# Attention keeps one 128-key tile of scores per head instead of two, and GpSimd masks the part that belongs to the query's own tile

## The chip, the cores and the metric

The kernel runs on one core of a Trainium2 chip. The metric is the time of one execution on the device, in microseconds (us). The engines are named as the profile names them: PE is TensorE (PEld its weight loads), DVE is VectorE, ACT is ScalarE, POOL is GpSimd, SP is SyncE, which issues the DMAs.

## What is computed

Two residual layers: a Mamba-2 block, a feed-forward net with 4-bit weights, sliding-window attention, and a ternary linear layer, each between layer norms. The change touches the attention alone:

```python
q = (x @ wq).reshape(B, S, N_Q_HEADS, HEAD_DIM)      # B 2, S 512, 32 query heads, 8 key heads, 128 wide
k = (x @ wk).reshape(B, S, N_KV_HEADS, HEAD_DIM)
v = (x @ wv).reshape(B, S, N_KV_HEADS, HEAD_DIM)
q = _rope(q, pos)
k = _rope(k, pos)
qg = q.reshape(B, S, N_KV_HEADS, G, HEAD_DIM)
scores = jnp.einsum('bqhgd,bshd->bhgqs', qg, k) * sm_scale
allowed = (j <= i) & (j > i - SLIDING_WINDOW)        # SLIDING_WINDOW 128
scores = jnp.where(allowed[None, None, None], scores, neg)
attn = jax.nn.softmax(scores, axis=-1)
out = jnp.einsum('bhgqs,bshd->bqhgd', attn, v).reshape(B, S, N_Q_HEADS * HEAD_DIM)
return out @ wo
```

With a window of 128 and tiles of 128 tokens, query row i of a tile sees keys 0 to i of its own tile and keys i+1 to 127 of the tile before. The two allowed parts are triangles that together fill one 128x128 square.

## The kernel before

The attention is a loop over 64 steps, `s` from 0 to 63. A step is one key head `j = s // 8` (a head group: one key head with its four query heads) and one tile of 128 tokens `t = s % 8`. The tiles 0 to 3 are the first sequence, 4 to 7 the second, so at `t % 4 == 0` there is no tile before: a one-tile step. The other 48 are two-tile steps. No scheduler decides anything: each engine runs its own program in the order in which it is written, and the engines meet at semaphores. Each engine's loop does at step s work for several steps at once:

- PE: `scores(s + 1)`; the first projection of the heads ahead (`item`); `turn(s)`, which transposes the probabilities, 128x128 each; `weigh(s - 1)`, probabilities times values, into the bank `pvb`; a second projection; `output(s - 2)`, the product with the weights `woh` and `wol` of this head group.
- DVE: `add(s - 3)`, `rest(s - 2)`, `largest(s + 1)` (mask, row maximum, its negative `nb`), `rope`, `inverse(s + 1)`, `low_probs(s)`.
- ACT: `high(s - 2)`; splitting weights for later (`own_high`, and at t = 2 `out_high`, which makes the high part `woh` of the output weights); `copy_values`; `exponential(s + 1)`; `move(s)`; `normalise(s + 1)`.
- POOL: `rope_add`; `own_low`, the low parts `wl` of the projection weights; at t = 2 the four low parts `wol` of the output weights. `output` of the group's first tile (s - 2 = 8j) stands in the very same step t = 2, and waits for `wo_low` one head at a time.

Every product is taken in three passes over parts of full and reduced precision (`product`, L92 to L94): high by high, high by low, low by high. So the probabilities exist as `ph` (made by `move`) and `pl` (made by `low_probs`, semaphore `p_low`).

Of the kernel before, what the change touches and what calls it, by code (L numbers as in the profile page):

```python
# [20 lines left out]
F32R = mybir.dt.float32r  # L21
# [1409 lines left out]
def second_half(k, n1, parts, x, out):  # L1431
# [51 lines left out]
    with ExitStack() as ctx:  # L1483
# [14 lines left out]
        vl = sb("vl", [P, NT, HD], F32R)  # L1498
        vT = sb("vT", [P, S])
        sc = sb("sc", [P, 2, QG, 2 * P])  # L1500
# [30 lines left out]
    (wqk_in, wo_in, table_in, proj, vt_mm, vt_moved, v_turned, v_moved, cosd, sind, roped, sc_mm, masked, maxed, nb_s, exp_s,  # L1531
     rec_s, norm_s, p_turned, p_moved, pv_mm, o_moved, o_low, out_mm, acc_s, wq_high, wq_low, wo_high, wo_low, v_low,
     p_low) = map(k.sem, (
         "wqk_in", "wo_head_in", "rope_in", "qk_projected", "v_done", "v_copied", "v_turned", "v_moved", "cos_done", "sin_done",
         "roped", "score_done", "score_masked", "score_max", "max_scaled", "score_exp", "sum_inverse",
         "prob_normed", "prob_turned", "prob_moved", "pv_done", "o_moved", "o_low",
         "wo_done", "attn_added", "wqk_high", "wqk_low", "wo_high", "wo_low", "v_low", "prob_low"))
# [81 lines left out]
    def ahead_items(s):  # L1619

        return (s + 1) // BT_ + 1, ((0,), (1, 2), (3, 4), (VT, VV))[(s + 1) % BT_]

    def emit(block, acc_done):
# [137 lines left out]
        def _(pool):  # L1761
# [158 lines left out]
        def _(pe):  # L1920
            def project(u, h):
# [9 lines left out]
                if h >= 2:  # L1931
                    pe.wait_ge(sind, 2 * (OWN * u + h - 1))
# [113 lines left out]
        def _(dve):  # L2046
            HF = HD // 2

            def rope(u, h):
# [6 lines left out]
                dve.tensor_tensor(ra[:, r % 2, :], src, cos[:, :], ALU.mult).then_inc(cosd, 1)  # L2056

                dve.tensor_tensor(rb[0:HF, r % 2, :], src[HF:HD], sin[HF:HD, :], ALU.mult).then_inc(sind, 1)
                dve.tensor_tensor(rb[HF:HD, r % 2, :], src[0:HF], sin[0:HF, :], ALU.mult).then_inc(sind, 1)  # L2059

            def low_values(u):

                if u >= HALVES:
# [4 lines left out]
                                  plain(vh[:, b * BT_:(b + 1) * BT_, :]), ALU.subtract).then_inc(v_low, 1)  # L2068

            def low_probs(s):  # L2070

                dve.wait_ge(p_moved, s + 1)
                for kt in range(first_tile(s), 2):
                    last = dve.tensor_tensor(flat(pl[:, kt, :, :]), turn_bank[kt], plain(flat(ph[:, kt, :, :])), ALU.subtract)
                last.then_inc(p_low, 1)

            def largest(s):

                w, s2 = keys(s), s % 2
                dve.wait_ge(sc_mm, s + 1)  # L2080
                if s >= 2:
                    dve.wait_ge(p_turned, s - 1)
                dve.tensor_tensor(sc[:, s2, :, w], score_bank[:, :, w],
                                  window[:, w].unsqueeze(1).broadcast_to([P, QG, w.stop - w.start]),
                                  ALU.add).then_inc(masked, 1)
                dve.wait_ge(masked, s + 1)
                dve.tensor_reduce(mx[:, s2, :], sc[:, s2, :, w], AX.X, ALU.max).then_inc(maxed, 1)
                dve.wait_ge(maxed, s + 1)
                dve.tensor_scalar(nb[:, s2, :], mx[:, s2, :], -SCALE, None, ALU.mult).then_inc(nb_s, 1)  # L2089

            def inverse(s):
# [3 lines left out]
                dve.reciprocal(rc[:, s2, :], sm[:, s2, :]).then_inc(rec_s, 1)  # L2095
# [144 lines left out]
        def _(act):  # L2240
# [255 lines left out]
```

## Time and profile before

| | |
|---|---|
| median of 3 runs | 2692.08 us (2688.4 to 2696.08) |
| the profiled execution | 2692.45 us, of which 2690.7 us from first to last instruction |
| PE busy, share of the span | 95% |
| DVE, ACT, POOL busy | 74%, 65%, 43% |
| granted PE clock, mean | 0.988 of 2.4 GHz |
| attention | about 1970 to 2660 us |

The busy shares are means over all stages. PE's durations overlap, since matmuls are pipelined, so what one costs is the distance from its start to the next one's start.

### The profile page before, as it was taken

Reading aid. Unit: us, or ns where it says so; the run is one execution under the profiler, and the core shown is the slowest. Engines: PE = TensorE matmul, PEld = TensorE weight load, DVE = VectorE, ACT = ScalarE, POOL = GpSimd, SP = SyncE. Lnnn points to the kernel's source line nnn. Section 1 sums busy time; section 2 is a strip of 40 time slices with the busy share of each in tenths; the row PEclk is TensorE's granted clock in tenths of the full one; section 3 lists DMA queues with packets and bytes.
Section 4 is the critical chain, followed back from the end, with each engine's and each line's share of the span. In section 5 each row is a group of like instructions: output and inputs, shape, how many; then the busy total and the mean of one; then the engine's idle time right before and its main releaser. Section 6 shows DMA issues by size and latency. Waiting matters only on the chain.

```text
span 2690.7 us, 37993 instructions
## 1 busy us (share of the span) xinstructions
PE 2558.1 (95%) x13359; PEld 2050.6 (76%) x13359; DVE 1988.1 (74%) x2824; ACT 1735.9 (65%) x3515; POOL 1163.6 (43%) x795
## 2 busy tenths in 40 slices
PE   6999999999999999999999997899999999999996
PEld 5687777787777787787787785688778888888874
DVE  4777877877877877877877879644477777777777
ACT  4767667667667667667667667897355555555553
POOL 2645645645646645645645653100432233322312
PEclk9999999999999999999999998999999999999998
DMA  5334334334334334334334333442100111001000
GB/s 168 110 110 137 99 111 137 102 111 136 104 111 132 105 113 134 104 112 137 102 112 136 104 118 98 133 118 71 73 33 8 40 40 40 19 22 40 16 1 32
DMA packets 168908, 244.08 MB, mean 91 GB/s; under 512 B 47632, under 2 KB 115344, under 8 KB 158352
## 3 DMA queue, kind: packets, MB, share of 16 engines
q1 hardware_dynamic: 168720, 241.65, 28.8%
q8 instruction: 109, 1.79, 0.3%
q14 instruction: 79, 0.65, 0.1%
HBM read 236.36 MB, written 5.24 MB: 90 GB/s over the span
## 4 chain that ended last, share of the span: by engine, by line
PE 76%; DVE 12%; issue 4%; POOL 4%; ACT 2%; DMA 0%; SPq 0%; DVEq 0%; POOLq 0%; ACTq 0%
PE mb L92 12%; PE mb L94 11%; PE mb L93 11%; PE bank L92 8%; PE bank L94 8%; PE bank L93 8%; PE pair L1960 3%; PE mb L589 3%; PE mb L601 3%; PE mb L611 2%; DVE tmp L954 2%; POOL uT L874 2%; DVE hs L982 2%; PE bank L1971 2%; PE mb L469 1%
## 5 line engine op out<-in xcount | busy, mean ns | idle before, releaser
L852 POOL TENSOR_TENSOR in_wl<-ring,in_wh 128x512 fp32r<-128x512 f32 x288 | 424.5, 1475 | 581.9 <-ACT in_wh L643 580.8
L92 PE MATMUL mb<-xh,in_wh 128*128 128x512 f32 x1152 | 479.6, 416 | 3.3 <-POOL in_wl L852 1.5
L954 DVE SCALAR_TENSOR_TENSOR tmp<-mb,cw,tmp 128x511 f32<-128x511 f32 (+2 forms) x480 | 357.3, 747 | 138.4 <-ACT tmp L767 126.5
L94 PE MATMUL mb<-xh,in_wl 128*128 128x512 f32 x1152 | 456.7, 396 | 0.0
L93 PE MATMUL mb<-xl,in_wh 128*128 128x512 f32 x1152 | 456.6, 396 | 0.0
L653 ACT ACTIVATE mix<-mix,msmall 128x128 f32<-128x128 f32 x1024 | 306.2, 388 | 48.3 <-DMA mix<-row_decays 48.3
L767 ACT ACTIVATE tmp<-mb,cw 128x512 f32<-128x512 f32 x160 | 124.6, 779 | 274.1 <-PE mb L94 274.1
L1786 POOL TENSOR_TENSOR qk<-ra,rb 128x512 f32<-128x512 f32 x80 | 102.9, 1286 | 448.3 <-DVE rb L2059 448.3
L92 PEld LDWEIGHTS mb<-xh,in_wh 128*128 128x128 f32 x1152 | 218.3, 189 | 57.2 <-issue 14.5
L94 PEld LDWEIGHTS mb<-xh,in_wl 128*128 128x128 f32 x1152 | 217.4, 189 | 52.1
L93 PEld LDWEIGHTS mb<-xl,in_wh 128*128 128x128 f32 x1152 | 218.1, 189 | 47.0 <-issue 4.1
L2281 ACT ACTIVATE sc<-sc,nb 128x256 f32<-128x256 f32 (+1 forms) x256 | 120.1, 471 | 140.5 <-DVE nb L2089 140.5
L92 PE MATMUL mb<-m_woh,m_uh 128*128 128x512 f32 x512 | 207.8, 406 | 1.4 <-DVE m_ul L1024 1.4
L874 POOL TENSOR_SCALAR uT<-uT,skip 128x512 f32<-128x512 f32 x128 | 203.8, 1595 | 0.9 <-PE mb L469 0.9
L94 PE MATMUL mb<-m_woh,m_ul 128*128 128x512 f32 x512 | 202.4, 395 | 0.0
L93 PE MATMUL mb<-m_wol,m_uh 128*128 128x512 f32 x512 | 202.4, 395 | 0.0
L643 ACT ACTIVATE in_wh<-ring 128x512 fp32r<-128x512 f32 x288 | 178.3, 619 | 9.2 <-DMA ring<-in_w_in 5.5
L92 PE MATMUL bank<-xh,wh 128*128 128x512 f32 x384 | 162.5, 423 | 1.4 <-DVE rb L2059 1.1
L94 PE MATMUL bank<-xh,wl 128*128 128x512 f32 x384 | 152.9, 398 | 0.0
L93 PE MATMUL bank<-xl,wh 128*128 128x512 f32 x384 | 152.5, 397 | 0.0
L970 DVE TENSOR_TENSOR mix<-mix,BTt 128x2048 f32<-128x2048 f32 x64 | 147.4, 2303 | 4.2 <-ACT mix L664 3.7
L1587 ACT ACTIVATE z<-z 128x768 f32<-128x768 f32 x196 | 147.0, 835 | 0.0
(272 smaller groups left out, 5982.1 us busy)
## 6 DMA issues: line engine op xcount, KB each, us to landing
ring<-in_w_in SPq DMA_DIRECT2D x288, 256.0 KB, 4.0
mix<-row_decays SPq DMA_DIRECT2D x64, 1024.0 KB, 5.5
tmp<-exp_rows SPq DMA_DIRECT2D x96, 256.0 KB, 4.0
wraw<-in_w_out SPq DMA_DIRECT2D x64, 256.0 KB, 4.7
wqkv<-in_w_qkv SPq DMA_DIRECT2D x8, 1536.0 KB, 6.3
q<-in_codes SPq DMA_DIRECT2D x14, 768.0 KB, 6.5
am<-in_scales SPq DMA_DIRECT2D x28, 384.0 KB, 5.1
wo<-in_w_o SPq DMA_DIRECT2D x8, 1024.0 KB, 4.8
```

Source lines behind the costliest of these rows:

```text
L92: pe.matmul(out, lh, rh, start=start, stop=False)
L93: pe.matmul(out, lh, rl, start=False, stop=False)
L94: return pe.matmul(out, ll, rh, start=False, stop=stop)
L643: act.activation(wh[:, it % 2, :], ring[:, it % RING, :], ACT.Copy).then_inc(w_high, 1)
L653: last = act.activation(mix[:, n % 2, h, :], mix[:, n % 2, h, :], ACT.Relu, bias=small[:, q % 2, AC, c, h:h + 1], scale=-1.0)
L767: act.activation(tmp[:, n % TMP, :], step_bank[n % 4][:, :], ACT.Identity, bias=cw[:, n, TAPS:TAPS + 1], scale=cw[:, n, TAPS - 1:TAPS]).th ...
L852: pool.tensor_tensor(wl[:, it % 2, :], ring[:, it % RING, :], plain(wh[:, it % 2, :]), ALU.subtract).then_inc(w_low, 1)
L874: pool.tensor_scalar(uT[:, j, :], uT[:, j, :], skip[:, q // B % 2, 2 * j:2 * j + 1], None, ALU.mult).then_inc(skipped, 1)
L954: ins = dve.scalar_tensor_tensor(out=tmp[:, n % TMP, a:], in0=step_bank[n % 4][:, 0:512 - a], scalar=cw[:, n, TAPS - 1 - a:TAPS - a], in1= ...
L970: dve.tensor_tensor(mix[:, n % 2, :, :], mix[:, n % 2, :, :], BTt[:, chunk(c)].unsqueeze(1).broadcast_to([P, GH, P]), ALU.mult).then_inc(m ...
L1587: act.activation(z[e][:, cols], q[e][:, cols] if i == 0 else z[e][:, cols], ACT.Prelu, bias=shift, scale=scale, alpha=bend).then_inc(bent, 1)
L2281: last = act.activation(sc[:, s % 2, h, w], sc[:, s % 2, h, w], ACT.Exp, bias=nb[:, s % 2, h:h + 1], scale=SCALE, accum_out=sm[:, s % 2, h ...
```

## The change

- The scores of a two-tile step end in one tile per head. A new ACT operation, `own_scores`, copies the scores against the query's own tile from the scores' bank into `sc`. DVE's `copy_predicated` then writes the scores against the tile before over those entries where the own key is not allowed. So `sc` has 4x128 columns, not 4x256, and maximum, exponential, normalisation, transposes, `move` and `low_probs` work on half as many columns in two-tile steps.
- `turn(s)` issues four transposes, not eight, and writes bank `s % 2` of two.
- The product with the values needs both tiles apart again. It is rewritten as (all probabilities) x (values of the tile before) + (probabilities of own keys) x (values of the own tile minus those of the tile before). The number of matmuls stays at six.
- The probabilities of own keys are made by POOL: `cut(s)` waits for `p_low` of step s and multiplies `ph` and `pl` by the 0/1 mask `causal`. PE waits for its semaphore `p_cut` halfway through `weigh(s)`. For the last two steps DVE does it.
- The values' differences are made by POOL too, in `split_steps`, once for every four steps, from a difference that DVE takes in `low_values`.
- Semaphores are merged (`rope_parts`, `row_s`), which changes no order.

The core of the diff; the rest of it renames semaphores:

```diff
@@ -1496,8 +1496,11 @@
         wol = sb("wol", [P, QG, D], F32R)
         vh = sb("vh", [P, NT, HD], F32R)
         vl = sb("vl", [P, NT, HD], F32R)
+        vs = sb("v_step", [P, BT_ - 1, HD])
+        vsh = sb("v_step_h", [P, B, BT_ - 1, HD], F32R)
+        vsl = sb("v_step_l", [P, B, BT_ - 1, HD], F32R)
         vT = sb("vT", [P, S])
-        sc = sb("sc", [P, 2, QG, 2 * P])
+        sc = sb("sc", [P, 2, QG, P])
         mx = sb("mx", [P, 2, QG])
         nb = sb("nb", [P, 2, QG])
         sm = sb("sm", [P, 2, QG])
@@
...
+    def two_tiles(s):
+
+        return s % BT_ != 0
+
...
+    def cut_by_pool(s):
+
+        return two_tiles(s) and s < STEPS - 2
...
+    allowed = k.causal[:, :].unsqueeze(1).broadcast_to([P, QG, P])
 
     def emit(block, acc_done):
 
@@
...
+            def cut(s):
+
+                pool.wait_ge(p_low, s + 1)
+                pool.tensor_tensor(ph[:, 1, :, :], plain(ph[:, 0, :, :]), allowed, ALU.mult)
+                pool.tensor_tensor(pl[:, 1, :, :], plain(pl[:, 0, :, :]), allowed, ALU.mult).then_inc(p_cut, 1)
+
+            def split_steps(u):
+                if u >= HALVES:
+                    return
+                b = u % B
+                pool.wait_ge(v_low, u + 1)
+                pool.tensor_tensor(vs[:, :, :], vs[:, :, :], plain(vl[:, b * BT_:(b + 1) * BT_ - 1, :]), ALU.subtract).then_inc(step_parts, 1)
+                pool.wait_ge(step_parts, 2 * u + 1)
+                pool.tensor_copy(vsh[:, b, :, :], vs[:, :, :]).then_inc(step_parts, 1)
+                pool.wait_ge(step_parts, 2 * u + 2)
+                pool.tensor_tensor(vsl[:, b, :, :], vs[:, :, :], plain(vsh[:, b, :, :]), ALU.subtract).then_inc(step_low, 1)
 
             rope_add(0, 0)
             rope_add(0, 1)
@@ -1797,8 +1835,13 @@
             for s in range(-1, STEPS):
                 j, t = s // NT, s % NT
                 u, items = ahead_items(s)
-                for h in items:
+                rope_add(u, items[0])
+                if s >= 0 and cut_by_pool(s):
+                    cut(s)
+                for h in items[1:]:
                     rope_add(u, h)
+                if t % BT_ == BT_ - 1:
+                    split_steps((s + 1) // BT_)
                 if s >= 0 and t < 4:
                     for h in ((0,), (1, 2), (3, 4), (OWN,))[t]:
                         if t == 2 and h == 3:
@@ -1964,12 +2007,10 @@
             def turn(s):
 
                 pe.wait_ge(norm_s, s + 1)
-                if s:
-                    pe.wait_ge(p_low, s)
-                for kt in range(first_tile(s), 2):
-                    for h in range(QG):
-                        last = pe.transpose(turn_bank[kt][:, h * P:(h + 1) * P],
-                                            sc[:, s % 2, h, kt * P:(kt + 1) * P], k.ident[:, :])
+                if s >= 2:
+                    pe.wait_ge(p_low, s - 1)
+                for h in range(QG):
+                    last = pe.transpose(turn_bank[s % 2][:, h * P:(h + 1) * P], sc[:, s % 2, h, :], k.ident[:, :])
                 last.then_inc(p_turned, 1)
 
             def weigh(s):
@@ -1979,9 +2020,16 @@
                 pe.wait_ge(v_low, s // BT_ + 1)
                 if s:
                     pe.wait_ge(o_low, s)
-                for kt in range(first_tile(s), 2):
-                    last = product(pe, pvb, (vh[:, t - 1 + kt, :], vl[:, t - 1 + kt, :]),
-                                   (flat(ph[:, kt, :, :]), flat(pl[:, kt, :, :])), kt == first_tile(s), kt == 1)
+                v = t - 1 if two_tiles(s) else t
+                last = product(pe, pvb, (vh[:, v, :], vl[:, v, :]), (flat(ph[:, 0, :, :]), flat(pl[:, 0, :, :])),
+                               True, not two_tiles(s))
+                if two_tiles(s):
+                    pe.wait_ge(step_low, s // BT_ + 1)
+                    if cut_by_pool(s):
+                        pe.wait_ge(p_cut, two_tile_steps(s))
+                    b, i = t // BT_, t % BT_ - 1
+                    last = product(pe, pvb, (vsh[:, b, i, :], vsl[:, b, i, :]),
+                                   (flat(ph[:, 1, :, :]), flat(pl[:, 1, :, :])), False, True)
                 last.then_inc(pv_mm, 1)
 
             def output(s):
@@
...
                 b = u % B
                 dve.wait_ge(v_moved, u + 1)
                 dve.tensor_tensor(vl[:, b * BT_:(b + 1) * BT_, :], bank_of(u, VV).rearrange("p (t d) -> p t d", d=HD),
-                                  plain(vh[:, b * BT_:(b + 1) * BT_, :]), ALU.subtract).then_inc(v_low, 1)
+                                  plain(vh[:, b * BT_:(b + 1) * BT_, :]), ALU.subtract)
+                if u:
+                    dve.wait_ge(step_low, u)
+                dve.tensor_tensor(flat(vs[:, :, :]), bank_of(u, VV)[:, HD:], plain(flat(vh[:, b * BT_:(b + 1) * BT_ - 1, :])),
+                                  ALU.subtract).then_inc(v_low, 1)
 
             def low_probs(s):
 
                 dve.wait_ge(p_moved, s + 1)
-                for kt in range(first_tile(s), 2):
-                    last = dve.tensor_tensor(flat(pl[:, kt, :, :]), turn_bank[kt], plain(flat(ph[:, kt, :, :])), ALU.subtract)
-                last.then_inc(p_low, 1)
+                if two_tiles(s) and not cut_by_pool(s):
+                    dve.tensor_tensor(pl[:, 0, :, :], turn_bank[s % 2].rearrange("p (h q) -> p h q", q=P), plain(ph[:, 0, :, :]),
+                                      ALU.subtract).then_inc(row_s, 1)
+                    dve.tensor_tensor(ph[:, 1, :, :], plain(ph[:, 0, :, :]), allowed, ALU.mult)
+                    dve.wait_ge(row_s, rows_of(STEPS, s - STEPS + 3))
+                    dve.tensor_tensor(pl[:, 1, :, :], plain(pl[:, 0, :, :]), allowed, ALU.mult).then_inc(p_low, 1)
+                else:
+                    dve.tensor_tensor(flat(pl[:, 0, :, :]), turn_bank[s % 2], plain(flat(ph[:, 0, :, :])),
+                                      ALU.subtract).then_inc(p_low, 1)
 
             def largest(s):
 
-                w, s2 = keys(s), s % 2
-                dve.wait_ge(sc_mm, s + 1)
-                if s >= 2:
-                    dve.wait_ge(p_turned, s - 1)
-                dve.tensor_tensor(sc[:, s2, :, w], score_bank[:, :, w],
-                                  window[:, w].unsqueeze(1).broadcast_to([P, QG, w.stop - w.start]),
-                                  ALU.add).then_inc(masked, 1)
+                s2 = s % 2
+                beyond = window[:, P:2 * P].unsqueeze(1).broadcast_to([P, QG, P])
+                if two_tiles(s):
+                    dve.wait_ge(sc_copied, two_tile_steps(s))
+                    dve.copy_predicated(sc[:, s2, :, :], beyond.bitcast(I32), score_bank[:, :, 0:P]).then_inc(masked, 1)
+                else:
+                    dve.wait_ge(sc_mm, s + 1)
+                    if s >= 2:
+                        dve.wait_ge(p_turned, s - 1)
+                    dve.tensor_tensor(sc[:, s2, :, :], score_bank[:, :, P:2 * P], beyond, ALU.add).then_inc(masked, 1)
                 dve.wait_ge(masked, s + 1)
-                dve.tensor_reduce(mx[:, s2, :], sc[:, s2, :, w], AX.X, ALU.max).then_inc(maxed, 1)
-                dve.wait_ge(maxed, s + 1)
-                dve.tensor_scalar(nb[:, s2, :], mx[:, s2, :], -SCALE, None, ALU.mult).then_inc(nb_s, 1)
+                dve.tensor_reduce(mx[:, s2, :], sc[:, s2, :, :], AX.X, ALU.max).then_inc(row_s, 1)
+                dve.wait_ge(row_s, rows_of(s, 1))
+                dve.tensor_scalar(nb[:, s2, :], mx[:, s2, :], -SCALE, None, ALU.mult).then_inc(row_s, 1)
 
...
@@ -2302,9 +2361,16 @@
                 act.wait_ge(p_turned, s + 1)
                 if s:
                     act.wait_ge(pv_mm, s)
-                for kt in range(first_tile(s), 2):
-                    last = act.activation(flat(ph[:, kt, :, :]), turn_bank[kt], ACT.Copy)
-                last.then_inc(p_moved, 1)
+                act.activation(flat(ph[:, 0, :, :]), turn_bank[s % 2], ACT.Copy).then_inc(p_moved, 1)
+
+            def own_scores(s):
+
+                if s >= STEPS or not two_tiles(s):
+                    return
+                act.wait_ge(sc_mm, s + 1)
+                if s >= 2:
+                    act.wait_ge(p_turned, s - 1)
+                act.activation(sc[:, s % 2, :, :], score_bank[:, :, P:2 * P], ACT.Copy).then_inc(sc_copied, 1)
 
 
             for m in range(MT):
@@ -2339,6 +2405,7 @@
                 u, items = ahead_items(s)
                 if 0 <= s - 2:
                     high(s - 2)
+                own_scores(s + 1)
...
```

On GpSimd, this is its program around step t = 2 of a head group, before (`qk` is `rope_add`, `wl` is `own_low`, `wol` the output weights' low parts):

```order
L1786 TENSOR_TENSOR qk<-ra,rb 128x512 [waits sin_done,cos_done] x2
L1766 TENSOR_TENSOR wl<-wqkv,wh 128x512 [waits wqk_high] x2
L1807 TENSOR_TENSOR wol<-wo,woh 128x512 [waits wo_high] x4
L1766 TENSOR_TENSOR wl<-wqkv,wh 128x512 [waits wqk_high] x2
L1786 TENSOR_TENSOR qk<-ra,rb 128x512 [waits sin_done,cos_done]
```

and the same place after the change (`ph` and `pl` from `causal` are `cut`):

```order
L1807 TENSOR_TENSOR qk<-ra,rb 128x512 [waits rope_parts]
L1812 TENSOR_TENSOR ph<-ph,causal 128x512 [waits prob_low]
L1813 TENSOR_TENSOR pl<-pl,causal 128x512
L1807 TENSOR_TENSOR qk<-ra,rb 128x512 [waits rope_parts]
L1788 TENSOR_TENSOR wl<-wqkv,wh 128x512 [waits wqk_high] x2
L1812 TENSOR_TENSOR ph<-ph,causal 128x512 [waits prob_low]
L1813 TENSOR_TENSOR pl<-pl,causal 128x512
L1850 TENSOR_TENSOR wol<-wo,woh 128x512 [waits wo_high] x4
L1788 TENSOR_TENSOR wl<-wqkv,wh 128x512 [waits wqk_high] x2
L1807 TENSOR_TENSOR qk<-ra,rb 128x512 [waits rope_parts]
```

The second pair, `cut(s)` of step t = 2, now stands ahead of the four `wol` of the same step, with its wait for `prob_low`, that is `p_low` of that step.

On PE, the part of step t = 2 from the transposes (`ident,sc`) to the first products with the output weights, after the change:

```order
L2013 MATMUL bank<-ident,sc 128x128 [waits prob_low,prob_normed]
L2013 MATMUL bank<-ident,sc 128x128 x3
L92 MATMUL bank<-ph,vh 128x512 [waits o_low,v_low,prob_low]
L93 MATMUL bank<-pl,vh 128x512
L94 MATMUL bank<-ph,vl 128x512
L92 MATMUL bank<-ph,v_step_h 128x512 [waits prob_cut,value_step_low]
L93 MATMUL bank<-pl,v_step_h 128x512
L94 MATMUL bank<-ph,v_step_l 128x512
L1986 MATMUL bank<-ident,vT 128x128 [waits rope_parts,v_copied]
L1986 MATMUL bank<-ident,vT 128x128 x3
L92 MATMUL bank<-woh,oh 128x512 [waits wo_low,attn_added,o_low]
L93 MATMUL bank<-wol,oh 128x512
```

Before, the first two rows were eight transposes, and the second product read `vh` and `vl` with no wait; the order of the rest and the wait for `wo_low` are as they were.

On ACT, the same step is now, in order: `high`, the new `own_scores` of step s + 1, four `out_high`, two `own_high`, `copy_values`, four exponentials (128x128 instead of 128x256), one `move` (instead of two operations), `normalise`.

## Rows read from the trace of the kernel before

**Rows 1.** Page: PE busy, its granted clock in 40 slices.

```profile
PE 2558.1 (95%) x13359; PEld 2050.6 (76%) x13359; DVE 1988.1 (74%) x2824; ACT 1735.9 (65%) x3515; POOL 1163.6 (43%) x795
...
PEclk9999999999999999999999998999999999999998
```

**Rows 2.** Busy us (count) of PE, PEld, DVE, ACT, POOL, 2200 to 2500 us.

```profile
2200.00:2500.00 300.00, 300.00 (x1455) 249.25 (x1453) 219.67 (x334) 164.86 (x471) 84.67 (x67) 1.00 0.08 27
```

**Rows 3.** What PE waited for, 1990 to 2640 us.

```profile
PE bank L92 <- DVE ol L2112: 6.3, 4, 3.7
...
PE bank L92 <- POOL wol L1807: 1.7, 4, 0.9
```

**Rows 4.** PE's timeline, one step t = 2: start, us, instruction.

```profile
2253.93 1.03 PE L1971 MATMUL bank<-ident,sc 128*128 128x128 f32 x8
2254.72 0.48 PE L92 MATMUL bank<-ph,vh 128*128 128x512 f32 x1
...
2256.21 0.60 PE L1943 MATMUL bank<-ident,vT 128*128 128x128 f32 x4
2256.56 0.48 PE L92 MATMUL bank<-woh,oh 128*128 128x512 f32 x1
...
2258.74 0.39 PE L92 MATMUL bank<-woh,oh 128*128 128x512 f32 x1
...
2259.42 0.83 PE L1960 MATMUL pair<-qk 128*128 128x128 f32 x6
```

**Rows 5.** POOL's timeline, steps t = 1 and t = 2.

```profile
2244.71 1.30 POOL L1786 TENSOR_TENSOR qk<-ra,rb 128x512 f32<-128x512 f32 x1 [4.81 <-DVE rb L2059]
2249.37 1.27 POOL L1786 TENSOR_TENSOR qk<-ra,rb 128x512 f32<-128x512 f32 x1 [3.35 <-DVE rb L2059]
2250.61 2.55 POOL L1766 TENSOR_TENSOR wl<-wqkv,wh 128x512 fp32r<-128x512 f32 x2
2253.13 5.00 POOL L1807 TENSOR_TENSOR wol<-wo,woh 128x512 fp32r<-128x512 f32 x4
```

**Rows 6.** ACT's timeline, steps t = 1 and t = 2.

```profile
2238.47 1.14 ACT L2248 ACTIVATE wh<-wqkv 128x512 fp32r<-128x512 f32 x2
...
2250.16 2.18 ACT L2256 ACTIVATE woh<-wo 128x512 fp32r<-128x512 f32 x4
...
2254.13 0.60 ACT L2265 ACTIVATE vT<-bank 128x512 f32<-128x512 f32 x1 [0.74 <-PE bank L94]
...
2256.60 1.06 ACT L2306 ACTIVATE ph<-bank 128x512 fp32r<-128x512 f32 x2
```

**Rows 7.** DVE's timeline, step t = 2: mask of the scores, low probabilities.

```profile
2251.34 1.23 DVE L2083 TENSOR_TENSOR sc<-pair,window 128x1024 f32<-128x1024 f32 x1 [0.34 <-PE pair L1960]
...
2257.69 1.29 DVE L2074 TENSOR_TENSOR pl<-bank,ph 128x512 fp32r<-128x512 f32 x2 [0.78 <-ACT ph L2306]
```

**Rows 8.** Groups by shape, 2200 to 2500 us (first three), and POOL's, whole span.

```profile
L2281 ACT ACTIVATE sc<-sc,nb 128x256 f32<-128x256 f32 x88 | 43.6, 497 | 50.6 <-DVE nb L2089 50.6
...
L2281 ACT ACTIVATE sc<-sc,nb 128x128 f32<-128x128 f32 x28 | 10.9, 391 | 19.0 <-DVE nb L2089 19.0
...
L2083 DVE TENSOR_TENSOR sc<-pair,window 128x512 f32<-128x512 f32 x7 | 4.8, 680 | 0.0
...
L861 POOL TENSOR_TENSOR tmp<-hs,msmall 128x1024 f32<-128x1024 f32 x48 | 94.7, 1973 | 9.7 <-issue 9.5 <-DVE hs L982 0.2
```

**Rows 9.** PE's timeline after an idle stretch near the end of attention.

```profile
2628.73 0.77 PE L92 MATMUL bank<-ph,vh 128*128 128x512 f32 x1 [3.67 <-DVE ol L2112]
...
2630.58 0.63 PE L93 MATMUL bank<-pl,vh 128*128 128x512 f32 x1
2631.00 0.63 PE L94 MATMUL bank<-ph,vl 128*128 128x512 f32 x1
```

**Rows 10.** The granted clock (the third number from the right) in that stretch.

```profile
2627.00:2628.00 1.00, 0.00 (x0) 0.00 (x0) 0.97 (x3) 0.00 (x0) 0.46 (x1) 0.50 0.00 0
...
2633.00:2634.00 1.00, 1.00 (x6) 0.82 (x5) 0.00 (x0) 1.00 (x5) 0.00 (x0) 1.00 0.00 0
```

More of the change, by code:

```diff
@@ L1530, in second_half @@
     LAST_ITEMS = STEPS - BT_ - 1
[L1531 to L1535, printed above, removed]
+    (wqk_in, wo_in, table_in, proj, vt_mm, vt_moved, v_turned, v_moved, rope_parts, roped, sc_mm, sc_copied, masked, row_s, exp_s,
+     norm_s, p_turned, p_moved, pv_mm, o_moved, o_low, out_mm, acc_s, wq_high, wq_low, wo_high, wo_low, v_low,
+     step_parts, step_low, p_low, p_cut) = map(k.sem, (
+         "wqk_in", "wo_head_in", "rope_in", "qk_projected", "v_done", "v_copied", "v_turned", "v_moved", "rope_parts",
+         "roped", "score_done", "score_copied", "score_masked", "score_rows", "score_exp",
          "prob_normed", "prob_turned", "prob_moved", "pv_done", "o_moved", "o_low",
-         "wo_done", "attn_added", "wqk_high", "wqk_low", "wo_high", "wo_low", "v_low", "prob_low"))
+         "wo_done", "attn_added", "wqk_high", "wqk_low", "wo_high", "wo_low", "v_low", "value_step_parts", "value_step_low", "prob_low", "prob_cut"))
     tern_mm, tern_y, out_s, rows_s = map(k.sem, ("tern_mm", "tern_y", "x_out", "last_rows"))
@@ L1621, in ahead_items, with two_tile_steps, rows_of @@
         return (s + 1) // BT_ + 1, ((0,), (1, 2), (3, 4), (VT, VV))[(s + 1) % BT_]
+    def two_tiles(s):
+        return s % BT_ != 0
+    def two_tile_steps(s):
+        return s - s // BT_
+    def cut_by_pool(s):
+        return two_tiles(s) and s < STEPS - 2
+    def rows_of(s, n):
+        return 3 * s + n
+    allowed = k.causal[:, :].unsqueeze(1).broadcast_to([P, QG, P])
     def emit(block, acc_done):
@@ L1931, in project @@
                 if h >= 2:
-                    pe.wait_ge(sind, 2 * (OWN * u + h - 1))
+                    pe.wait_ge(rope_parts, 3 * (OWN * u + h - 1))
                 for c in range(KD):
@@ L1940, in turn_values @@
                 pe.wait_ge(vt_moved, u + 1)
-                pe.wait_ge(sind, 2 * OWN * (u + 1))
+                pe.wait_ge(rope_parts, 3 * OWN * (u + 1))
                 for t in range(BT_):
@@ L2055, in rope @@
                     dve.wait_ge(roped, r - 1)
[L2056 to L2059 removed]
+                dve.tensor_tensor(ra[:, r % 2, :], src, cos[:, :], ALU.mult).then_inc(rope_parts, 1)
+                dve.tensor_tensor(rb[0:HF, r % 2, :], src[HF:HD], sin[HF:HD, :], ALU.mult).then_inc(rope_parts, 1)
+                dve.tensor_tensor(rb[HF:HD, r % 2, :], src[0:HF], sin[0:HF, :], ALU.mult).then_inc(rope_parts, 1)
             def low_values(u):
@@ L2094, in inverse @@
                 dve.wait_ge(exp_s, s + 1)
-                dve.reciprocal(rc[:, s2, :], sm[:, s2, :]).then_inc(rec_s, 1)
+                dve.reciprocal(rc[:, s2, :], sm[:, s2, :]).then_inc(row_s, 1)
             def add(s):
@@ L2276, in exponential @@
             def exponential(s):
-                w = keys(s)
-                act.wait_ge(nb_s, s + 1)
+                act.wait_ge(row_s, rows_of(s, 2))
                 for h in range(QG):
-                    last = act.activation(sc[:, s % 2, h, w], sc[:, s % 2, h, w], ACT.Exp, bias=nb[:, s % 2, h:h + 1],
+                    last = act.activation(sc[:, s % 2, h, :], sc[:, s % 2, h, :], ACT.Exp, bias=nb[:, s % 2, h:h + 1],
                                           scale=SCALE, accum_out=sm[:, s % 2, h:h + 1])
@@ L2285, in normalise @@
             def normalise(s):
-                w, s2 = keys(s), s % 2
-                act.wait_ge(rec_s, s + 1)
+                s2 = s % 2
+                act.wait_ge(row_s, rows_of(s, 3))
                 for h in range(QG):
-                    last = act.activation(sc[:, s2, h, w], sc[:, s2, h, w], ACT.Copy, scale=rc[:, s2, h:h + 1])
+                    last = act.activation(sc[:, s2, h, :], sc[:, s2, h, :], ACT.Copy, scale=rc[:, s2, h:h + 1])
                 last.then_inc(norm_s, 1)
```

3 lines of the change are left out of this document (1 added, 2 removed).

## The prediction, as it was made before the changed kernel ran

> **What bounds the kernel now.** I read the page first, then the busy times in stretches, then the waits, then the timelines of one step. The page says that PE is busy for 95% of the span at nearly full clock, DVE for 74%, POOL for 43% [rows 1]. In the attention it is sharper: PE is busy in all of the 300 us from 2200 on, and its clock is full, while DVE has 27% to spare (219.67 busy of 300) and POOL 72% (84.67) [rows 2]. The list of what PE waited for between 1990 and 2640 us has only crumbs [rows 3]: 6.3 us for DVE's `ol`, near the end, and 1.7 us, in 4 waits, for POOL's `wol`. So in the attention PE's own work is the time: what is taken from PE is gained, and whatever makes PE wait is lost. The second row of the waits matters more than its size: PE arrives at `wol` hardly before POOL has it. There is no slack in that handover.
>
> **The gain: four transposes fewer in 48 steps.** In a two-tile step eight transposes start at 2253.93 and the next matmul at 2254.72 [rows 4]: 0.79 us, 0.10 each. Four fewer save 0.39 us of PE. Six steps of the eight in a head group are two-tile ones, 48 in all: 18.9 us if nothing else happens. The six matmuls of `weigh` stay. On the other engines the change is lighter too: a mask over 512 columns takes 680 ns where 1024 take 1230 [rows 7, 8], an exponential over 128 columns 391 ns instead of 497 [rows 8]. That lies beside PE and is worth nothing by itself, except in the last steps (below). What is added is hidden in most steps: `own_scores` should cost what another 512-column copy from such a bank does, 0.60 us (`vT`, rows 6), so ACT loses it and gets back 4 x 0.11 us from the exponentials, as much from `normalise`, and 0.5 us from the halved `move`. `copy_predicated` is in no row; it reads a bank and a mask as the mask addition of 680 ns does, so I take 0.7 us, with 1.2 us (the old 1024-column one) as upper bound and 0.4 us below; DVE's 27% covers either. If DVE had no room, the excess would come 48 times.
>
> **The price: `cut` on POOL.** Its two operations are 128x512 tensor-tensor ones on SBUF. Four such, `wol`, take 5.00 us [rows 5], 1.25 each; one with a broadcast operand and 1024 columns takes 1973 ns [rows 8], 0.99 for 512. So a `cut` is 2.0 to 2.5 us, and I take 2.5, since the former is from another stage. The load is no problem: per head group of about 74 us, 6 x 2.5 us and twice three operations on 384 columns (about 0.95 us each) add some 21 us to an engine that has 72% free.
>
> The place is the problem. POOL's program at step t = 2 now reads: `cut(s)`, then the four `wol`. `cut(s)` waits for `p_low` of that same step, and `p_low` comes at the step's end: `low_probs` runs at 2257.69 for 1.29 us, until 2258.98 [rows 7]. PE wants the first `wol` at 2256.56, in the same step, for `output(s - 2)` [rows 4]; before, POOL began them at 2253.13 and ended at 2258.13, just ahead of PE, which took the last head at 2258.74 [rows 4, 5]. POOL does not pass over a waiting instruction: the high parts that `wl` needs were made at 2238.47 to 2239.6 by ACT [rows 6], POOL sat idle for 4.81 us before 2244.71 and again for 3.35 us before 2249.37 waiting for DVE's `rb`, and did `wl` only behind that, at 2250.61 [rows 5].
>
> So step t = 2 goes after the change as follows, told in the times of this trace:
>
> 1. ACT: the scores are in the bank when DVE starts on them, 2251.3 [rows 7]. `own_scores` takes 0.6, to 2251.9. The four `woh` (2.18) and two `wh` (1.14) follow, to about 2255.2; `vT` 0.6, to 2255.8. Before, from the end of `vT` (2254.7) four exponentials lasted until `move` at 2256.60 [rows 6], 1.9 us; four times 0.106 us less is 1.5, so to 2257.3. One `move` instead of 1.06 for two: 0.55, to 2257.9.
> 2. DVE: `low_probs`, one operation instead of two, 0.7 us with its start: `p_low` at 2258.7. That is within 0.3 us of before: the halved work pays for `own_scores` and its wait.
> 3. POOL: `cut` 2.5, to 2261.2; the first `wol` at 2262.5, the fourth at 2266.2.
> 4. PE: `vT`'s transposes follow the shortened `turn` and end near 2256.2. Then it idles for 6.3 us, and takes the four heads at POOL's pace. The last head's three matmuls start at 2266.3.
>
> Now the clock. After 3.67 us of waiting, PE's matmuls stood 0.43 us apart [rows 9], the granted clock was 0.50, the lower of its two levels, 1.2 GHz, from within that wait until about 2632.6, and full again at 2633 [rows 10]: 3.9 us after work came back. Here the wait is longer, so work comes back at 1.2 GHz. At POOL's pace of 1.25 us a head, three matmuls at 0.43 still fit; the last head may be at either level: 0.7 us or 1.3. `output` ends at 2267.0 to 2267.6, where it ended at 2259.42 before, when the next step's scores began [rows 4]. That is 7.6 to 8.2 us late; I take 8.0. What the lower clock still takes from the next step is nothing if it recovers in 3.9 us, as there; if it lasts 3 us longer, 1.4 us. I take 0.6. Together 8.6 us in each of 8 head groups: 68.8 us. The Trainium skill, page "TensorE: Matmul & The Clock Gate", section "HAM oscillation — how this bites in real kernels", says that a loop that waits long enough in each round starts each round's matmuls cold. By that rule, the trace agrees in the one wait of its length that it has, each of the eight waits pays the clock anew; if none did, the sum would be about 8 x 0.9, 7 us, smaller.
>
> After the wait nothing else is late: the other engines have run ahead as far as the semaphores let them. What queues behind `wol` on POOL is `wl` of the next group (needed one step and more later), `rope_add` (DVE's `rope` comes only after PE's next projection, near 2272) and `cut` of step 3, which then ends near 2277, while PE needs it near 2281. In the other steps `cut` has some 6 us between `p_low` and the second half of `weigh`, for 2.5.
>
> **The sum**, against the profiled execution's 2692.45 us (0.4 above the median, 2692.08): waits at `wol` +68.8. Transposes: only 5 of 6 two-tile steps per group count, since the saving of step t = 2 lies inside the wait: 40 x 0.39 = -15.8. The last steps, where DVE's and ACT's chain and not PE's work sets the pace (the longest wait of rows 3, 3.7 us, is there): `largest` is 1.1 us shorter, the exponentials 0.4, `own_scores` 0.6 plus its handover longer, and the last two steps' masks on DVE cost two operations of 0.4 to 0.7 each: I take -1, between -5 and +3. Total +52: **2744 us**.
>
> **The rivals.**
> - *The wait is hidden (the other side).* If POOL had the first `wol` by 2256.2 and the rest at its pace, only the saving would be left: 2692.45 - 18.9 - 1 = 2673 us. It needs `p_low` of step t = 2 at about 2252.4. The transposes of that step start at 2253.93 [rows 4]. Only if POOL ran `wol` ahead of the waiting `cut` could it be; rows 5 and 6 speak against it. 3%. The Trainium skill, page "PSUM — Partial Sum Buffer", section "Engine vs sequencer instructions", calls GpSimd's queue strictly first-in first-out; that rule too leaves no room for this rival.
> - *`p_low` comes much earlier.* The floor: transposes end 2254.3, `move` 0.55, `low_probs` 0.7, so 2255.6; then all is 3.1 us less late per group: 8 x 5.5 - 15.8 - 1, 2720 us. ACT would have to do `move` before the exponentials, which its order does not. A `cut` at 2.0 us gives 0.5 of it. 8%.
> - *A second wait.* If POOL's masking is slower than 1.25 us (1.9 would do), or step 3's `cut`, behind `wol` and `wl`, misses its 4 us of slack, or the lower clock lasts through the whole following step: 1.5 to 3 us more per group, 2756 to 2768 us. 15%.
> - *The expected case*, 2730 to 2756: 72%. Something unseen, 2%.
>
> The range goes by the bounds: below, a `cut` of 2.0 us, no clock cost and -5 at the end, 8 x 7.1 - 15.8 - 5 = +36, 2728, and on toward the floor case, 2720; above, 8 x (8.2 + 1.4) - 15.8 + 3 = +64, 2756, and the second wait, 2766. A measurement of this kernel can tell about 0.3%, 8 us, from no change. Faster by more than that: 3%; within it: 2%; slower: 95%.
>
> **What the changed profile would show.** Right: PE waits for `wol` 8 times, some 6 us for the first head each time, and is at 1.2 GHz behind it; POOL's `cut` at t = 2 waits for `pl` and starts near the end of that step's `low_probs`; four transposes per step; no wait of PE for `cut`; between the waits, two-tile steps 0.4 us shorter. Wrong: no wait at `wol`, or long ones for the second half of `weigh` (the reason would then be POOL's load), or two-tile steps no shorter (then the transposes were hidden under something).

## The result, and the profile after

The changed kernel takes 2735.07 us (median of 4 runs, 2732.03 to 2737.05), against 2690.43 us for the kernel before on the same chip (4 runs, 2688.4 to 2696.08): a ratio of 1.0162, 95% interval 1.0145 to 1.0178, or about 44 us more. The forecast was 2744 us and slower.

These are lines of its page; the second compares with [rows 1]. The last is one of its costliest groups (busy us, mean ns of one, then the engine's idle time before them and what ended it):

```profile
span 2735.1 us, 37686 instructions
...
PE 2555.4 (93%) x13167; PEld 2045.8 (75%) x13167; DVE 1919.2 (70%) x2796; ACT 1704.5 (62%) x3515; POOL 1323.2 (48%) x935
...
L92 PE MATMUL bank<-woh,oh 128*128 128x512 f32 x256 | 109.6, 428 | 47.2 <-POOL wol L1850 46.0
```

There are 192 PE instructions fewer, 48 x 4, and DVE and ACT are less busy, as the change intends. The new thing is the last row: before its products with the output weights PE was idle for 46.0 us because of POOL's `wol`. The list of what PE waited for from 1970 to 2690 us compares with [rows 3] (total us, times, longest):

```profile
PE bank L92 <- POOL wol L1850: 46.0, 8, 5.9
PE bank L92 <- DVE ol L2172: 8.5, 5, 6.8
```

Eight waits for `wol`, one in each head group, and none for `cut`. A step t = 2 on PE compares with [rows 4]:

```profile
2266.59 1.89 PE L2003 MATMUL pair<-qk 128*128 128x256 f32 x8
...
2271.11 0.60 PE L2013 MATMUL bank<-ident,sc 128*128 128x128 f32 x4
2271.47 0.47 PE L92 MATMUL bank<-ph,vh 128*128 128x512 f32 x1
...
2272.94 0.60 PE L1986 MATMUL bank<-ident,vT 128*128 128x128 f32 x4
2279.39 0.76 PE L92 MATMUL bank<-woh,oh 128*128 128x512 f32 x1 [5.84 <-POOL wol L1850]
2279.95 0.63 PE L93 MATMUL bank<-wol,oh 128*128 128x512 f32 x1
2280.37 0.63 PE L94 MATMUL bank<-woh,ol 128*128 128x512 f32 x1
...
2284.64 1.33 PE L2003 MATMUL pair<-qk 128*128 128x128 f32 x8
2285.73 0.48 PE L92 MATMUL bank<-xh,wh 128*128 128x512 f32 x1
2286.05 0.39 PE L93 MATMUL bank<-xl,wh 128*128 128x512 f32 x1
```

PE is through with `vT` 7.0 us after the step's start, stands still for 5.84 us, and then works at the lower clock: its matmuls are 0.43 us apart, not 0.23. POOL in the same step, to compare with [rows 5]:

```profile
2267.44 2.54 POOL L1788 TENSOR_TENSOR wl<-wqkv,wh 128x512 fp32r<-128x512 f32 x2
2275.53 1.26 POOL L1812 TENSOR_TENSOR ph<-ph,causal 128x512 fp32r<-128x512 f32 x1 [5.55 <-DVE pl L2131]
2276.75 1.27 POOL L1813 TENSOR_TENSOR pl<-pl,causal 128x512 fp32r<-128x512 f32 x1
2277.98 4.95 POOL L1850 TENSOR_TENSOR wol<-wo,woh 128x512 fp32r<-128x512 f32 x4
```

POOL too is idle, for 5.55 us, though the high parts `woh` that `wol` needs are made by 2271.19 (next rows): its program waits for `p_low` ahead of the masks. What ended that wait, on ACT and then on DVE (compare [rows 6, 7]):

```profile
2268.52 0.60 ACT L2373 ACTIVATE sc<-pair 128x512 f32<-128x512 f32 x1 [1.07 <-PE pair L2003]
2269.01 2.18 ACT L2316 ACTIVATE woh<-wo 128x512 fp32r<-128x512 f32 x4
...
2274.15 0.58 ACT L2364 ACTIVATE ph<-bank 128x512 fp32r<-128x512 f32 x1
```

```profile
2269.15 0.76 DVE L2140 COPY_PREDICATED sc<-window,pair 128x512 f32<-128x512 int32 x1 [0.97 <-ACT sc L2373]
...
2274.76 0.69 DVE L2131 TENSOR_TENSOR pl<-bank,ph 128x512 fp32r<-128x512 f32 x1 [0.30 <-ACT ph L2364]
```

A step's length is the distance from the first matmul of one step's scores to that of the next. Read off PE's timeline for all steps, it gives this table of the attention (us; a typical head group, then the ends):

| kernel | t = 1 | t = 2 | t = 3 | t = 4 | t = 5 | t = 6 | t = 7 | the 8 steps t = 2, sum | first to last scores |
|---|---|---|---|---|---|---|---|---|---|
| before | 11.70 | 10.01 | 8.75 | 11.93 | 11.70 | 10.01 | 8.75 | 82.83 | 649.51 |
| after | 11.24 | 17.3 or 18.05 | 8.3 to 8.7 | 11.93 | 11.25 | 9.56 | 8.29 | 139.79 | 688.42 |

t = 0 is 11.93 us in both. The first group differs: its t = 2 was 12.73 us before already and is 17.22 us now. In the last group t = 2 went from 10.02 to 16.41 us. The difference in the last column, 38.9 us, is 57.0 in the steps t = 2, -15.4 in the others up to step 58, and -2.7 in steps 59 to 61. From the last scores to the first product of the layer behind 1.1 us more are spent than before. Ahead of the attention the two profiled executions differ by 4.5 us (the first scores at 1971.46 and 1975.92), though nothing is changed there. That start lay anywhere from 1966.08 to 1975.92 us in the ten profiles of this case, so comparisons of parts below are made within the attention.

### The profile page after: what moved, and what is told of

Read it like the earlier page. It is cut to its first block, busy times and chain, and to the rows that moved or that the text cites. A ratio compares the mean times of both kernels' runs of the same rounds, so it can differ in the third digit from the quotient of the medians.

```text
span 2735.1 us, 37686 instructions
## 1 busy us (share of the span) xinstructions
PE 2555.4 (93%) x13167; PEld 2045.8 (75%) x13167; DVE 1919.2 (70%) x2796; ACT 1704.5 (62%) x3515; POOL 1323.2 (48%) x935
## 4 chain that ended last, share of the span: by engine, by line
PE 75%; DVE 12%; POOL 5%; issue 4%; ACT 3%; DMA 0%; SPq 0%; DVEq 0%; POOLq 0%; ACTq 0%
PE mb L92 11%; PE mb L94 11%; PE mb L93 11%; PE bank L92 8%; PE bank L94 8%; PE bank L93 8%; PE pair L2003 3%; PE mb L589 3%; PE mb L601 3%; PE mb L611 2%; DVE tmp L954 2%; POOL uT L874 2%; DVE hs L982 2%; PE mb L469 1%; POOL tmp L861 1%
## 5 line engine op out<-in xcount | busy, mean ns | idle before, releaser
L868 POOL TENSOR_TENSOR rr<-rr,m_ones 128x1 f32<-128x1 f32 x64 | 89.2, 1394 | 140.6 <-DVE rr L1001 140.6
L2357 ACT ACTIVATE oh<-bank 128x512 fp32r<-128x512 f32 x64 | 38.1, 595 | 187.0 <-PE bank L94 187.0
L92 PE MATMUL bank<-woh,oh 128*128 128x512 f32 x256 | 109.6, 428 | 47.2 <-POOL wol L1850 46.0
```

Of the source, the lines that this page charges most:

```text
L92: pe.matmul(out, lh, rh, start=start, stop=False)
L868: pool.tensor_tensor(rr[:, r:r + 1], rr[:, r:r + 1], ones[:, 1:2], ALU.pow).then_inc(rr_s, 1)
```

## The experiments

All but the third start from the changed kernel. The first four ran on one chip, with 2690.36 us for the kernel before there (17 runs), the last four on another, with 2694.35 us (15 runs); the ratios are to those times.

**1. `wol` ahead of `cut`.** POOL's four operations moved up in its program:

```diff
                 rope_add(u, items[0])
+                if s >= 0 and t == 2:
+                    for e in range(QG):
+                        pool.wait_ge(wo_high, QG * j + e + 1)
+                        pool.tensor_tensor(wol[:, e, :], wo[:, e, :], plain(woh[:, e, :]),
+                                           ALU.subtract).then_inc(wo_low, 1)
                 if s >= 0 and cut_by_pool(s):
                     cut(s)
...
-                        if t == 2 and h == 3:
...
```

> The changed kernel with one move on GpSimd: at step t = 2 of a head group the four low parts of the output weights (wol) stand ahead of cut, not behind it. Theory (wol queued behind cut's wait for p_low is what costs): PE's 8 waits for wol, 46.0 us, go, the steps t = 2 fall from 17.2 to 18.1 us to about 9.6 (12.3 in the first group), 61 us in all: 2735 - 61 = 2674 us, about 0.6% faster than before. Rival 1 (POOL's added load costs, wherever it stands): PE now waits for cut or for wol instead, and at least half of the 61 us stays: 2700 us or more. Rival 2 (the clock, started by any small wait): the low-clock stretches stay.

Measured: 2670.2 us, ratio 0.9921 (0.9908 to 0.9934). The steps t = 2 sum to 80.15 us (9.56 each, 13.17 in the first group); all else in the attention up to step 58 is as in the changed kernel, but that the steps t = 3 are all 8.32 or 8.33 us long. The waits of PE from 1990 to 2640 us, and POOL in a step t = 2:

```profile
PE bank L92 <- DVE ol L2172: 11.3, 5, 6.8
...
PE bank L92 <- POOL wol L1842: 2.6, 4, 1.8
```

```profile
2237.32 2.53 POOL L1788 TENSOR_TENSOR wl<-wqkv,wh 128x512 fp32r<-128x512 f32 x2
2239.81 5.03 POOL L1842 TENSOR_TENSOR wol<-wo,woh 128x512 fp32r<-128x512 f32 x4
2245.43 1.28 POOL L1812 TENSOR_TENSOR ph<-ph,causal 128x512 fp32r<-128x512 f32 x1 [0.58 <-DVE pl L2131]
2246.67 1.30 POOL L1813 TENSOR_TENSOR pl<-pl,causal 128x512 fp32r<-128x512 f32 x1
```

`wol` now fills the time in which POOL waited, and `cut` follows when its input is there, 0.58 us later. The same instructions in another order: the change with this order is faster than the kernel before by 0.8%. Both rivals fall: no more than 2.6 us of waits for `wol` and none for `cut` are left, and the mean granted clock of the profiled run is 0.989, as before the change (0.988), against 0.978 in the changed kernel.

**2. DVE makes the masked copies, POOL none.**

```diff
     def cut_by_pool(s):
-        return two_tiles(s) and s < STEPS - 2
+        return False
...
-                if two_tiles(s) and not cut_by_pool(s):
+                if two_tiles(s):
...
```

The lines left out give the order of DVE's copies a semaphore of their own.

> The changed kernel with the masked copies of the probabilities made by DVE in all 48 two-tile steps, in low_probs, as the last two steps do it already; POOL's program has no cut, and wol stands where it stood before. Theory: no wait at wol, since nothing in POOL's queue waits for p_low; DVE gets 46 x 1.37 us more, 63 us, and has room for it (it is 73% busy): 2674 us, as with wol moved. Rival (DVE's work in a step is a chain, not a mean): p_low comes 1.4 us later and the second rope of the step too, PE waits for rb or p_low in each such step: 2690 us or more.

Measured: 2674.89 us, ratio 0.9939 (0.9926 to 0.9953). What PE waited for, 1990 to 2640 us:

```profile
PE bank L92 <- POOL wol L1850: 3.9, 4, 2.3
```

Of 46.0 us of waits for `wol` 3.9 are left, with `wol` where it was before, so they came from what stands ahead of it. DVE has the room, 78% busy from 2200 to 2500 us (233.47 of 300). But the steps t = 2 last 9.89 us in six groups, not 9.56, and 14.84 in the first: the second `rope` of step t = 1 stands behind `low_probs`, which is now longer, POOL's `wl` and `wol` stand behind its `rope_add`, and PE meets them a little late. The rival had a grain of truth there, and again at the end, where step 60 takes 7.91 us instead of 6.73 and step 59 7.16 instead of 6.95; in the other steps it had none.

**3. The kernel before, with nothing but the wait.**

```diff
                         if t == 2 and h == 3:
+                            pool.wait_ge(p_low, s + 1)
                             for e in range(QG):
```

> The kernel before with nothing of the change, but one wait more: GpSimd waits for p_low of step t = 2 ahead of the four wol. The mechanism alone, without cut. Theory: p_low is there 9.57 us after the step's start, the first wol 1.25 later, PE stands still for 3.8 us where it wanted it at 7.15, and ends the step at 15.4 to 16.0 us instead of 10.01, by whether the clock is low at the last head: 5.4 to 6.0 us a group, about 43 us in all (the first group has 2.7 us of it already): 2733 us. Rival (the waiting is caused by the lengths of cut and of the new copies, not by the place in the queue): less than 15 us more than before.

Measured: 2738.37 us, ratio 1.0169 (1.0152 to 1.0187); the steps t = 2 sum to 129.25 us, 46.4 more than before. POOL, then PE, in one of them:

```profile
2268.65 2.55 POOL L1766 TENSOR_TENSOR wl<-wqkv,wh 128x512 fp32r<-128x512 f32 x2
2277.38 4.96 POOL L1808 TENSOR_TENSOR wol<-wo,woh 128x512 fp32r<-128x512 f32 x4 [6.18 <-DVE pl L2075]
```

```profile
2278.79 0.77 PE L92 MATMUL bank<-woh,oh 128*128 128x512 f32 x1 [3.66 <-POOL wol L1808]
2279.35 0.63 PE L93 MATMUL bank<-wol,oh 128*128 128x512 f32 x1
```

One wait, and the kernel before is as slow as the changed one. This is the mechanism by itself. PE waits less long here than in the changed kernel (3.66 us, not 5.84), since no `cut` of 2.45 us stands between the wait and `wol`; but nothing has become lighter either.

**4. Eight transposes again, with `wol` ahead of `cut`.**

```diff
-                for h in range(QG):
-                    last = pe.transpose(turn_bank[s % 2][:, h * P:(h + 1) * P], sc[:, s % 2, h, :], k.ident[:, :])
+                for h in range(QG * (2 if two_tiles(s) else 1)):
+                    last = pe.transpose(turn_bank[s % 2][:, h % QG * P:(h % QG + 1) * P], sc[:, s % 2, h % QG, :], k.ident[:, :])
```

> The kernel with wol ahead of cut, and every two-tile step's four transposes issued twice (the same values into the same places). Theory (PE's own work is the time, and the transposes taken away are the gain): 48 x 0.39 to 0.45 us more than with wol moved, 19 to 22 us: 2693 to 2696 us, level with the kernel before. Rival (the gain comes from lighter DVE and ACT steps, the transposes were hidden under weight loads): less than 8 us more.

Measured: 2689.49 us, ratio 0.9999 (0.9988 to 1.0011), 19 us more than with four transposes. Up to step 58 its steps have the lengths of the kernel before: 11.69, 10.02, 8.75, 11.93, with 12.72 in the first group. A step t = 2 on PE, from its scores to the next ones:

```profile
2204.17 1.89 PE L2003 MATMUL pair<-qk 128*128 128x256 f32 x8
...
2208.70 1.03 PE L2013 MATMUL bank<-ident,sc 128*128 128x128 f32 x8
...
2214.19 1.05 PE L2003 MATMUL pair<-qk 128*128 128x128 f32 x8
```

DVE and ACT do the light work of the changed kernel here, and it gains nothing until the last steps: 6.80, 6.75 and 6.36 us for steps 59 to 61, where the kernel before takes 7.46, 7.77 and 7.17.

**5. `cut` made twice.**

```diff
                 pool.tensor_tensor(ph[:, 1, :, :], plain(ph[:, 0, :, :]), allowed, ALU.mult)
-                pool.tensor_tensor(pl[:, 1, :, :], plain(pl[:, 0, :, :]), allowed, ALU.mult).then_inc(p_cut, 1)
+                pool.tensor_tensor(pl[:, 1, :, :], plain(pl[:, 0, :, :]), allowed, ALU.mult).then_inc(cut_once, 1)
+                pool.wait_ge(cut_once, two_tile_steps(s))
+                pool.tensor_tensor(ph[:, 1, :, :], plain(ph[:, 0, :, :]), allowed, ALU.mult)
+                pool.tensor_tensor(pl[:, 1, :, :], plain(pl[:, 0, :, :]), allowed, ALU.mult).then_inc(p_cut, 1)
```

> The changed kernel with cut's two masked copies made twice on GpSimd, the second time behind a semaphore of the first (same values). Theory: only the cut that stands ahead of wol, one in each head group, is on PE's path, so the price is 8 x 2.6 = 21 us: 2756 us, all of it in the steps t = 2, and the five other two-tile steps of a group keep their length. Rival (POOL is too slow for the masks as such): all 46 cuts cost, up to 46 x 2.6 = 120 us, and PE waits for the second half of the product with the values.

Measured: 2757.33 us, ratio 1.0241 (1.0223 to 1.026). The steps t = 2 sum to 160.34 us, 20.6 more than in the changed kernel; the others keep their length up to step 59. Only step 60 grows too, from 6.73 to 10.83 us. In it PE waits for the masked copies themselves:

```profile
2670.47 0.47 PE L92 MATMUL bank<-ph,v_step_h 128*128 128x512 f32 x1 [2.29 <-POOL pl L1817]
```

Of 46 doubled cuts those at t = 2 cost, and near the end one more. POOL's load is not the trouble.

**6. The same doubling, with `wol` ahead of `cut`**, that is the edits of experiments 1 and 5 together:

```diff
                 rope_add(u, items[0])
+                if s >= 0 and t == 2:
+                    for e in range(QG):
...
+                pool.wait_ge(cut_once, two_tile_steps(s))
...
```

> The kernel with wol ahead of cut, and the masked copies made twice. The slack of each cut against PE there: 6.2 us at t = 1, 2.9 at t = 2, 3.7 at t = 3 of a head group. Theory: no cut is waited for itself; but cut of t = 1 stands ahead of wl and, through them, of wol, which has 0.6 us of slack, so wol is 2.6 us later: 1.5 to 2 us in each step t = 2, 12 to 16 us in all: 2682 to 2686 us. Rival (cut has 2.9 us of slack or more everywhere, so 2.6 more are hidden): 2670 us, as with cut made once.

Measured: 2692.33 us, ratio 0.9995 (0.9986 to 1.0005). The steps t = 2 sum to 95.83 us, 15.7 more than in experiment 1: six of them last 11.63 to 11.66 us instead of 9.56, the first 16.35 instead of 13.17, and the last, which has no `wl` ahead of `wol`, is as it was. POOL around `wol`:

```profile
2249.31 1.27 POOL L1817 TENSOR_TENSOR pl<-pl,causal 128x512 fp32r<-128x512 f32 x1
2250.54 1.30 POOL L1808 TENSOR_TENSOR qk<-ra,rb 128x512 f32<-128x512 f32 x1
2251.80 2.54 POOL L1789 TENSOR_TENSOR wl<-wqkv,wh 128x512 fp32r<-128x512 f32 x2
2254.29 1.29 POOL L1846 TENSOR_TENSOR wol<-wo,woh 128x512 fp32r<-128x512 f32 x1
```

With the first place mended, the `cut` of step t = 1 is the next thing ahead of `wol`: POOL has no idle time left between that `cut` and `wol`. The rest of the loss is in the last steps (step 60: 10.81 us instead of 6.73), where PE waits for the second half of the product with the values; the expectation did not have it.

**7. PE works through the wait**, in the changed kernel:

```diff
+                if s % NT == 2:
+                    for n in range(24):
+                        pe.matmul(turn_bank[(s + 1) % 2], xh[:, 0, 0:P], xh[:, 0, 0:S], start=n == 0, stop=n == 23)
                 if s >= 2:
                     output(s - 2)
```

> The changed kernel with 24 matmuls more in each step t = 2, ahead of the product with the output weights, into a bank that nobody reads (5.6 us of PE at full clock, which ends just before the first wol comes). The wait stays, but PE works through it. Theory (part of a step t = 2 is the lower clock after the wait): the clock stays full, the steps t = 2 last 17.2 to 17.3 us instead of 17.2 to 18.05, the low-clock tail in the step after goes too: 3 to 4 us less than the changed kernel, 2731 us. Rival (the clock's part is the larger one, 1 us or more per group): 2726 us or less. Rival (filling delays the product): 2740 us or more.

Measured: 2727.82 us, ratio 1.0127 (1.0107 to 1.0147). PE in one step t = 2:

```profile
2271.93 5.74 PE L2078 MATMUL bank<-xh 128*128 128x512 f32 x24
...
2278.10 0.47 PE L92 MATMUL bank<-woh,oh 128*128 128x512 f32 x1 [0.43 <-POOL wol L1850]
2279.25 0.50 PE L92 MATMUL bank<-woh,oh 128*128 128x512 f32 x1 [0.21 <-POOL wol L1850]
...
2282.54 1.05 PE L2003 MATMUL pair<-qk 128*128 128x128 f32 x8
```

24 matmuls more, and the kernel is no slower. The granted clock (third number from the right) stays full:

```profile
2278.00:2280.00 2.00, 1.69 (x6) 0.97 (x6) 0.00 (x0) 0.00 (x0) 2.00 (x2) 1.00 0.00 0
2280.00:2282.00 2.00, 1.43 (x5) 0.76 (x5) 0.00 (x0) 0.00 (x0) 2.00 (x3) 1.00 0.00 0
```

With that the steps t = 2 last 17.31 us in six groups alike, and the attention up to the last scores is 685.63 us, 2.8 less than in the changed kernel. That is what the lower clock costs there: 2.8 us of some 57. By the ratios the gain is 0.35%, 9 us, with intervals that leave 2 to 16; the profiles bear out 2.8 of it, all in the steps t = 2 and t = 3, and nothing that would give the rest.

**8. `wol` ahead of `cut`, and `wl` behind both.**

```diff
                 if s >= 0 and t < 4:
-                    for h in ((0,), (1, 2), (3, 4), (OWN,))[t]:
+                    for h in ((0,), (), (1, 2, 3, 4), (OWN,))[t]:
```

> The kernel with wol ahead of cut, and in addition wl of the items 1 and 2 moved from step t = 1 to behind cut of step t = 2, so that wol starts as soon as woh is there. Theory: only the first head group has a wait for wol left (2.6 us, its step t = 2 lasts 13.2 us); it shrinks by some 2 us, the other groups stay at 9.56: 2668 us, not to be told from 2670. Rival (the late wl makes PE's projections or the weights' loads wait): 2675 us or more.

Measured: 2671.01 us, ratio 0.9918 (0.9904 to 0.9933). The first group's step t = 2 falls from 13.17 to 10.76 us, the waits for `wol` from 2.6 to 0.6 us, and the attention from 628.48 to 626.02 us up to the last scores. By time it cannot be told from experiment 1; both beat the kernel before.

## Why the prediction was right

Its steps, one by one:

- **PE's own work is the time.** Right: experiment 4 puts back four transposes and nothing else, and the steps have the lengths of before to 0.02 us, with DVE and ACT lighter.
- **The transposes: 0.39 us a step, -15.8 us.** Each four are worth 0.44 to 0.46 us (11.70 to 11.24, 8.75 to 8.29), a little more than their share of eight. I counted 40 steps; outside the last ones and the waits there are 36, which is -16.3 us, or -15.4 with the 0.9 us that the clock takes from the steps t = 3. The two errors cancel, which is luck.
- **`cut` in front of `wol`, 7.6 to 8.2 us late.** The mechanism is as foreseen, and its times nearly so: `p_low` 8.86 us after the step's start (foreseen 9.3), `cut` 2.45 us (2.5), PE's restart at 12.80 (13.1), its next step at 18.05 or 17.3 (17.6 to 18.2). The place is shown by experiments 1 and 3, from both sides.
- **8.6 us in each of 8 groups, 68.8 us.** This term was mis-sized: it measured 57.9, 57.0 in the steps t = 2 and 0.9 in the steps t = 3 behind them. Six groups lost 7.25 to 8.04 us each in t = 2. The first lost only 4.5, since its step t = 2 was 12.73 us long before already: the 1.7 us of waits for `wol` in [rows 3] were all there, and I multiplied a middle group by eight. The last lost 6.4 us. So the prediction's reading that the handover of `wol` had no slack holds for the first group alone; in the middle group of [rows 4, 5] the first `wol` was there some 2.2 us ahead of PE and the last 0.6. Its head group of about 74 us was misread too: the eight steps of the table add up to 84.8 us. Nothing in the sum hangs on that.
- **The clock, 0.6 us a group behind the wait**, and up to 0.6 in the last head. Its fall is as foreseen, its price is less: 2.8 us in all by experiment 7. In three of the six middle groups, those with a step t = 2 of 17.3 to 17.4 us, it had recovered by the last head. The rows on which this rests, windows of 2 us in the changed kernel with the granted clock third from the right:

```profile
2276.00:2278.00 2.00, 0.00 (x0) 0.00 (x0) 1.16 (x2) 0.38 (x1) 2.00 (x3) 1.00 0.00 0
2278.00:2280.00 2.00, 0.61 (x2) 0.56 (x3) 0.00 (x0) 0.00 (x0) 2.00 (x3) 0.60 0.00 0
2280.00:2282.00 2.00, 2.00 (x6) 1.48 (x5) 0.00 (x0) 0.00 (x0) 2.00 (x3) 0.50 0.00 0
2282.00:2284.00 2.00, 2.00 (x6) 1.52 (x6) 0.00 (x0) 0.00 (x0) 2.00 (x2) 0.50 0.12 25
2284.00:2286.00 2.00, 2.00 (x11) 1.81 (x11) 1.12 (x2) 1.06 (x2) 1.40 (x2) 0.70 0.82 315
```

  PE had stopped at about 2273.5; the clock still was full until 2278, 0.50 from 2280 to 2284, and full again within 2284 to 2286. The Trainium skill, page "TensorE: Matmul & The Clock Gate", section "HAM oscillation — how this bites in real kernels", says of a loop that waits long enough in each round that each round starts cold; the trace agrees, in all eight groups the matmuls came back 0.43 us apart, at the lower clock. It cost little here because POOL would have set nearly the same pace: a head's three matmuls at 0.43 take 1.28 us, and POOL makes one `wol` in 1.25. What the lower clock costs falls on the last head and on what comes behind it.
- **The last steps, -1 us.** Measured -2.7 in the last steps of the loop and +1.1 after them, -1.6. Experiment 4 has most of that gain in them with eight transposes, so it comes from DVE's and ACT's shorter chain, as foreseen.
- **Nothing else late.** Right for the changed kernel, whose list of waits has none for `cut`. Experiments 5 and 6 show where it would have ended: with `cut` 2.6 us longer, step 60 waits as well.

The sum: +57.0 - 15.4 - 2.7 + 1.1 = +40 us in the attention, against +52 foreseen, and nearly all of the difference is the mis-sized term of the eight groups. The 44.6 us between the medians are that and the scatter of the part before it.

## What to carry to other kernels

An operation added to an engine with 72% of its time free can still make a kernel slower: what counts is what stands behind the operation in that engine's queue while it waits, and who needs that. Ask of each added wait which instructions of other jobs now lie behind it, and put those that are ready ahead of it. Here the same work in another order is the difference between 1.6% slower and 0.8% faster.

Look at the handovers that are just in time before the change (here 1.7 us of waits in the list, and 0.6 us of slack in the timeline), and look at them in the first and last rounds of the loop too before multiplying.

## What the runs showed beside that

- `copy_predicated` with a mask from SBUF and data from a PSUM bank took 752 ns for 128x512 in the attention, against 680 for the masked addition of the same size.
- POOL's masked copies (128x512, one operand broadcast over the heads) took 1.28 to 1.29 us, as its plain subtractions did; the 0.99 us for 512 columns of the row from another stage [rows 8] was not reached. Its copy of 128x384 took 0.50 us, a subtraction of that size 1.02.
- Four transposes of 128x128 less in a step took 0.45 us off, though eight of them stood 0.10 us apart.
- In experiment 2 DVE's two masked copies, which read and write SBUF alone, took 0.98 and 1.08 us on average, where its subtraction of the same size from a PSUM bank took 0.68. POOL's operations beside them were longer than in the changed kernel: `wl` 1.42 us instead of 1.29, the copy of 128x384 0.81 instead of 0.50. Which of the two engines held up which was not tested.
